# Clearing the semaphores at the end of a stage: SyncE alone, or a fifth on each of the five engines

## The chip, the cores and the metric

The kernel runs on one core of one Trainium2 chip. A core has five engines with a stream of instructions each: TensorE (PE in the views, PEld for its weight loads and its sequencer), VectorE (DVE), ScalarE (ACT), GpSimd (POOL) and SyncE (SP), which has no datapath here and issues DMAs. They are tied together by semaphores alone. The metric is the device time of one execution in microseconds. Everything below is read from one profiled execution of the kernel before and from three timed ones.

## The reference

One decoder layer on x (32 sequences, 64 tokens, 256 channels), 2048 tokens in all:

```
x = x + gated_slot_attention(layernorm(x))        # 16 heads: q,k,v,w projections, short convolutions, decays
x = x + cross_attention(layernorm(x), ctx_1024)   # 16 heads, keys and values from ctx, RMS-normed q and k
x = x + mixture_of_experts(layernorm(x))          # 8 experts, the 2 best of each token, softmaxed gates
```

In the first part the reference runs a scan over tokens with two decaying states per head, Sk and Sv:

```
Sk = Sk * gt + k_t (x) bw ;  Sv = Sv * gt + bw (x) v_t ;  a = softmax(q_t Sk * SCALE) ;  o_t = a Sv
```

The kernel computes it in matrix form, pair of sequences by pair, and returns the layer's output.

## The kernel before, in words

`decoder_layer` puts five blocks one behind the other. In a block each engine has its own written-out order, made by hand, with waits on semaphores between the engines; at the end of a block all five meet in a barrier.

1. `gsa_block`: the attention with decays. 64 units (4 groups of 512 tokens by 16 heads), software-pipelined over four units, three products of split numbers for each projection (L480). It ends with `far_flag`, an integer that says whether any decay was too steep for this form.
2. `gsa_general_block`: the same attention computed without that restriction. Every engine loads `far_flag` (L1070) and jumps over its whole body when it is 0 (L1071). In the profiled execution it jumped.
3. `cross_prep_block`: layernorm, turned copies of x and ctx, high and low halves of the cross-attention's weights. SyncE issues its loads, `ctx_all` first (L1357).
4. `cross_block`: cross-attention, 64 units in a loop.
5. `experts_block`: gates and experts, unrolled; SyncE stores one pair of sequences at a time (L1900) and waits for the last store.

The semaphores of a stage come from `stage_semaphores` (L81), which notes each in the list `used`. When the stage is left, a block of its own clears them, one instruction for each semaphore, and that block ends with a barrier as all blocks do. There are three such places:

- behind `gsa_general_block`, its 6 semaphores;
- directly behind that, the 103 of `gsa_block`;
- behind `experts_block`, at the end of the program, the 91 that blocks 3 to 5 share.

In the barrier (its instructions carry the line of the block that ends, L92 for the clearing blocks) ACT, DVE, PE and SP each run a DRAIN that counts up one semaphore; POOL waits for four counts and then raises a second semaphore, on which the others wait in an EVENT_SEMAPHORE. An engine whose part of a block is empty goes straight to its DRAIN.

At the start of `gsa_block` the function `prime` (L199 is the line that its instructions carry) raises semaphores by a constant, one instruction for each, on PE, ACT, DVE and POOL. These rows are used below.

Of the kernel before, what the change touches and what calls it, by code (L numbers as in the profile page):

```python
# [79 lines left out]
@contextmanager  # L80
def stage_semaphores(nc):  # L81


    with ExitStack() as ctx:
        used = []

        def sem(name):
            used.append(ctx.enter_context(nc.semaphore(name)))
            return used[-1]

        yield sem
        with nc.Block() as block:  # L92
            @block.sync
            def _(sp):
                for s in used:
                    sp.sem_clear(s)


def gsa_block(nc, sems, ins, x_view, x_all, xT_all, f1T, g1T, beta, Wo, cst, consts, far_flag):
# [2172 lines left out]
```

## Time and profile before

| | us |
|---|---|
| timed runs, median of 3 (lowest, highest) | 1687.03 (1684.32, 1688.88) |
| profiled execution, its device time | 1686.59 |
| profiled execution, first to last instruction (span) | 1684.8 |
| PE busy | 1573.7 (93%) |
| DVE busy | 1372.9 (81%) |
| ACT busy | 1224.8 (73%) |
| POOL busy | 716.6 (43%) |

Busy time counts work of the engines' datapaths; instructions of the sequencers (semaphores, branches, clears, DRAIN) are not in it, so a stretch in which only these run shows as idle on all engines. A "q" behind an engine's name in a row marks its sequencer. The span runs from the first instruction to the last, the clears and the barrier at the end included.

### The profile page before, as it was taken

What the parts mean: (1) busy time and instruction counts of PE and PEld (TensorE: products, weight loads), DVE (VectorE), ACT (ScalarE), POOL (GpSimd) and SP (SyncE); (2) the same over time, 40 slices, a digit from 0 to 9 for tenths busy, and PEclk for the clock granted to TensorE, in tenths of its full rate; (3) what the DMA queues carried; (4) which work ended last, traced back from release to release, by engine and by line L of the source; (5) the groups of instructions that cost most, each with busy time, mean ns of one, the idle gap of its engine ahead of it and who ended that gap; (6) DMA issues with size and microseconds to landing.
All of it is one profiled execution on the core that took longest, in us unless ns stands there. A gap on an engine that the chain in (4) does not pass through costs nothing. (4 is left out here: it accounts for less than half of the span.)

```text
span 1684.8 us, 39516 instructions
## 1 busy us (share of the span) xinstructions
PE 1573.7 (93%) x13863; PEld 1289.2 (77%) x13867; DVE 1372.9 (81%) x2432; ACT 1224.8 (73%) x3987; POOL 716.6 (43%) x1078
## 2 busy tenths in 40 slices
PE   6789999999999999999999998279999999997997
PEld 3568888878888878888888886258888888886786
DVE  4769999989999999999999996436776776775776
ACT  2569999989999989999999996156666666664210
POOL 3246666666666666666666664131101011110210
PEclk8899999999999999999999999579999999999899
DMA  4001111111101111111101110320000000000000
GB/s 144 32 19 46 47 47 47 36 43 47 47 32 47 47 47 32 47 47 47 48 32 47 47 47 1 128 98 2 1 0 0 0 0 0 0 0 1 13 19 19
DMA packets 16235, 59.31 MB, mean 35 GB/s; under 512 B 2104, under 2 KB 6336, under 8 KB 15168
## 3 DMA queue, kind: packets, MB, share of 16 engines
q1 hardware_dynamic: 16192, 58.76, 10.4%
q8 instruction: 24, 0.39, 0.1%
q14 instruction: 19, 0.16, 0.0%
HBM read 56.66 MB, written 2.10 MB: 35 GB/s over the span
## 5 line engine op out<-in xcount | busy, mean ns | idle before, releaser
L480 PE MATMUL bank<-x_high,w_high 128*128 (+1 forms) x512 | 228.0, 445 | 11.4 <-POOL w_low L325 11.1
L480 PE MATMUL bank<-x_high,w_low 128*128 (+1 forms) x512 | 204.1, 399 | 0.0
L480 PE MATMUL bank<-x_low,w_high 128*128 (+1 forms) x512 | 203.2, 397 | 0.0
L325 POOL TENSOR_TENSOR w_low<-head_weights,w_high 128x1024 fp32r<-128x1024 f32 x64 | 153.5, 2398 | 5.1
L847 DVE SCALAR_TENSOR_TENSOR k_chan<-bank,head_weights,k_chan 128x504 f32<-128x504 f32 (+2 forms) x192 | 139.9, 729 | 3.9 <-ACT k_chan L676 1.6
L335 POOL CAST o_high<-o_chan 128x512 fp32r<-128x512 f32 x64 | 39.1, 612 | 243.7 <-DVE o_chan L881 243.7
L847 DVE SCALAR_TENSOR_TENSOR w_chan<-bank,head_weights,w_chan 128x504 f32<-128x504 f32 (+2 forms) x192 | 139.2, 725 | 4.1 <-ACT w_chan L676 4.1
L847 DVE SCALAR_TENSOR_TENSOR q_chan<-bank,head_weights,q_chan 128x504 f32<-128x504 f32 (+2 forms) x192 | 139.3, 725 | 2.1 <-ACT q_chan L676 1.9
L847 DVE SCALAR_TENSOR_TENSOR v_chan<-bank,head_weights,v_chan 128x504 f32<-128x504 f32 (+2 forms) x192 | 138.3, 720 | 0.1
L480 PEld LDWEIGHTS bank<-x_high,w_high 128*128 128x128 f32 x512 | 98.5, 192 | 27.1 <-issue 13.4
L480 PEld LDWEIGHTS bank<-x_high,w_low 128*128 128x128 f32 x512 | 97.8, 191 | 23.2
L1725 ACT CAST x_pc_high<-x_bank 128x256 fp32r<-128x256 f32 x64 | 23.9, 373 | 124.6 <-PE x_bank L1661 124.6
L480 PEld LDWEIGHTS bank<-x_low,w_high 128*128 128x128 f32 x512 | 98.9, 193 | 12.3 <-issue 0.2
L536 PE MATMUL outacc<-Wo_high,o_high 128*128 128x256 f32 x256 | 97.8, 382 | 4.5 <-POOL o_low L343 4.5
L701 ACT ACTIVATE probs<-bank,nmax 128x128 f32<-128x128 f32 x256 | 90.7, 367 | 6.6 <-DVE nmax L869 2.0
L1571 POOL COPY x_ctxg<-ctx_all 128x128 f32 (+1 forms) x16 | 4.7, 292 | 203.6 <-PE x_bank L1667 203.6
L1772 DVE COPY x_q_chan<-x_bank 128x512 f32<-128x512 f32 x64 | 44.4, 693 | 54.4 <-PE x_bank L1623 54.2
L753 ACT ACTIVATE osq<-bank 128x128 f32<-128x128 f32 x256 | 67.4, 278 | 21.7 <-PE bank L579 21.7
L772 ACT ACT_TABLE_LOAD x64 | 82.1, 1283 | 1.1
L778 ACT ACT_TABLE_LOAD x64 | 82.1, 1283 | 1.1
L2106 DVE SCALAR_TENSOR_TENSOR x_all<-e_y,e_gates,x_all 128x256 f32<-128x256 f32 x128 | 61.8, 483 | 25.9 <-PE e_y L1968 22.0
L1776 DVE TENSOR_TENSOR x_k_tok<-x_bank,x_rr 128x512 f32<-128x512 f32 x64 | 44.3, 692 | 47.3 <-ACT x_rr L1717 47.3
(249 smaller groups left out, 5397.3 us busy)
## 6 DMA issues: line engine op xcount, KB each, us to landing
head_weights<-in_w_heads SPq DMA_DIRECT2D x64, 648.5 KB, 3.9
x_all<-in_x SPq DMA_DIRECT2D x4, 512.0 KB, 8.6
Wo<-in_Wo SPq DMA_DIRECT2D x1, 2048.0 KB, 11.3
prep_raw<-in_xWq SPq DMA_DIRECT2D x2, 1024.0 KB, 6.9
prep_Wo<-in_xWo SPq DMA_DIRECT2D x2, 1024.0 KB, 9.7
experts<-in_experts SPq DMA_DIRECT2D x1, 2048.0 KB
out<-x_all SPq DMA_DIRECT2D x16, 128.0 KB, 1.7
prep_raw<-in_xWk SPq DMA_DIRECT2D x1, 1024.0 KB, 8.6
```

The lines of the kernel that those rows point to most:

```text
L325: pool.tensor_tensor(w_low[par][:], hw[par][:, 0:W_F2], w_high[par][:], ALU.subtract).then_inc(S["w_low_s"], 1)
L335: pool.tensor_copy(o_high[:], o_chan[:]).then_inc(S["o_high_s"], 1)
L480: last = pe.matmul(bank[:], weights[par][:, cols], inputs[:, turn, kk, :], start=(kk + i == 0), stop=(kk == KH - 1 and i == 2))
L536: last = pe.matmul(outacc[p // 2][:, p % 2, :], pc(o_part, p), Wo_part[:], start=False, stop=False, skip_group_check=True)
L701: last = act.activation(pc(probs, p), pc(bank1, p), ACT.Exp, bias=nmax[:, p:p + 1], accum_out=Z[:, p:p + 1])
L753: last = act.activation(pc(osq, p), pc(bank2, p), ACT.Square, accum_out=ssq[:, p:p + 1])
L772: act.preload_act_table_set("silu_and_others")
L778: act.preload_act_table_set("natural_log_exp_and_others")
L847: dve.scalar_tensor_tensor(out=d3[:, :, shift:T], in0=x3[:, :, 0:T - shift], scalar=weights[:, c:c + 1], in1=d3[:, :, shift:T], op0=ALU.mu ...
L1772: dve.tensor_copy(q[:], bank2[:]).then_inc(S["q_s"], 1)
L1776: dve.tensor_tensor(heads(k_tok), heads(bank0), over(rr[:, 0:QH], P), ALU.mult).then_inc(S["k_tok_s"], 1)
L2106: dve.scalar_tensor_tensor(out=xp, in0=y[n % RING][:, e, :], scalar=gates[g % 2][:, p, which:which + 1], in1=xp, op0=ALU.mult, op1=ALU.add ...
```

## The change

`stage_semaphores` clears the same semaphores. The list is dealt out in turn: SyncE takes every fifth from the first, ScalarE from the second, VectorE from the third, GpSimd from the fourth, TensorE from the fifth. Nothing else differs.

```diff
         with nc.Block() as block:
             @block.sync
             def _(sp):
-                for s in used:
+                for s in used[0::5]:
                     sp.sem_clear(s)
+
+            @block.scalar
+            def _(act):
+                for s in used[1::5]:
+                    act.sem_clear(s)
+
+            @block.vector
+            def _(dve):
+                for s in used[2::5]:
+                    dve.sem_clear(s)
+
+            @block.gpsimd
+            def _(pool):
+                for s in used[3::5]:
+                    pool.sem_clear(s)
+
+            @block.tensor
+            def _(pe):
+                for s in used[4::5]:
+                    pe.sem_clear(s)
```

SyncE's instructions before, from the clearing of the general block's semaphores to the first loads of the next block. L96 is a clear (named ISA), L1357 and L1358 are the first loads of `cross_prep_block`; DRAINs and waits are not listed.

```order
L96 ISA x6
L92 UNCONDITIONAL_BRANCH
L93 UNCONDITIONAL_BRANCH
L96 ISA x103
L92 UNCONDITIONAL_BRANCH
L1355 UNCONDITIONAL_BRANCH
L1357 DMA ctx_all<-in_ctx 128x16x128
L1358 DMA prep_raw<-in_xWk 128x2048
```

The same stretch of SyncE in the changed kernel, whose lines behind L111 stand 20 higher:

```order
L96 ISA x2
L92 UNCONDITIONAL_BRANCH
L93 UNCONDITIONAL_BRANCH
L96 ISA x21
L92 UNCONDITIONAL_BRANCH
L1375 UNCONDITIONAL_BRANCH
L1377 DMA ctx_all<-in_ctx 128x16x128
L1378 DMA prep_raw<-in_xWk 128x2048
```

Of 109 clears ahead of the loads 23 are left on SyncE; the loads stand in the same order.

TensorE before, at the same place: the jump's end (L1071), then the first work of `cross_prep_block`, transposes of ctx (L1380).

```order
L1071 UNCONDITIONAL_BRANCH
L1373 UNCONDITIONAL_BRANCH
L1380 MATMUL prep_ctx_turned<-cst,ctx_all 128x128 x16
L1388 MATMUL prep_turned<-cst,prep_xn 128x128 x32
L1398 MATMUL prep_product<-prep_Wo,prep_WvT 128x256 x16
```

TensorE in the changed kernel; L116 is its clear.

```order
L116 ISA
L92 UNCONDITIONAL_BRANCH
L113 UNCONDITIONAL_BRANCH
L116 ISA x20
L92 UNCONDITIONAL_BRANCH
L1393 UNCONDITIONAL_BRANCH
L1400 MATMUL prep_ctx_turned<-cst,ctx_all 128x128 x16
L1408 MATMUL prep_turned<-cst,prep_xn 128x128 x32
```

TensorE has 1 and 20 clears there that it did not have; ACT and DVE have 1 and 21, POOL 1 and 20. At the end of the program SyncE has 19 in place of 91, the other four 18 each.

## Rows read from the trace of the kernel before

**Rows 1.** Windows by stage: busy time and count of each engine, granted clock, DMA.
```profile
core 0: us, PE busy (x) PEld busy (x) DVE busy (x) ACT busy (x) POOL busy (x), PEclk, DMA share, GB/s
0.00:1063.80 1063.80, 1009.81 (x9095) 829.99 (x9099) 960.48 (x1482) 903.66 (x2457) 633.94 (x921) 0.98 0.14 45
1063.80:1073.31 9.51, 0.00 (x0) 0.00 (x0) 0.00 (x0) 0.00 (x0) 0.00 (x0) 0.50 0.02 4
1073.31:1114.72 41.41, 19.18 (x81) 15.53 (x81) 21.68 (x59) 20.28 (x27) 16.09 (x11) 0.66 0.52 186
1114.72:1128.90 14.18, 10.68 (x42) 7.93 (x42) 2.71 (x5) 6.06 (x37) 2.73 (x8) 0.55 0.30 127
1128.90:1558.20 429.30, 419.42 (x4122) 342.54 (x4118) 299.41 (x684) 278.19 (x1438) 48.71 (x130) 1.00 0.00 0
1558.20:1679.30 121.10, 114.57 (x528) 93.19 (x528) 88.62 (x203) 16.60 (x29) 15.16 (x9) 0.95 0.05 18
1679.30:1684.80 5.50, 0.00 (x0) 0.00 (x0) 0.00 (x0) 0.00 (x0) 0.00 (x0) 0.61 0.00 0
```

**Rows 2.** Line 96 in three stretches: count, ns min/median/max, first and last start.
```profile
L96 SPq EVENT_SEMAPHORE_RANGE_CLEAR  x6: 25/30/39, 1065.9 to 1066.3; - x6
...
L96 SPq EVENT_SEMAPHORE_RANGE_CLEAR  x103: 25/30/49, 1066.5 to 1073.0; - x103
...
L96 SPq EVENT_SEMAPHORE_RANGE_CLEAR  x91: 25/29/30, 1679.3 to 1684.5; - x91
```

**Rows 3.** Line 92, the barriers behind clears 1 to 6 and 7 to 109.
```profile
L92 PEldq DRAIN  x1: 8/8/8, 1066.0 to 1066.0; - x1
L92 SPq DRAIN  x1: 7/7/7, 1066.3 to 1066.3; - x1
...
L92 DVEq DRAIN  x1: 10/10/10, 1066.6 to 1066.6; - x1
L92 PEldq DRAIN  x1: 8/8/8, 1066.6 to 1066.6; - x1
L92 SPq DRAIN  x1: 7/7/7, 1073.0 to 1073.0; - x1
```

**Rows 4.** Line 92, the barrier behind the clears at the end.
```profile
L92 PEldq DRAIN  x1: 13/13/13, 1679.4 to 1679.4; - x1
L92 SPq DRAIN  x1: 7/7/7, 1684.6 to 1684.6; - x1
```

**Rows 5.** Waits from 1063 to 1115 us: us in total, times, longest.
```profile
ACT L1411 <- PE prep_ctx_turned L1380: 27.6, 1, 27.6
PE prep_ctx_turned L1380 <- DMA ctx_all<-in_ctx: 16.6, 1, 16.6
DVE prep_eps L1430 <- PEq L92: 9.5, 1, 9.5
```

**Rows 6.** Line 1357, the first load behind the barrier.
```profile
L1357 SPq DMA_DIRECT2D ctx_all<-in_ctx x1: 866/866/866, 1073.3 to 1073.3; - x1
...
DMA to landing us min/median/max: 6.6/6.6/6.6
```

**Rows 7.** Line 199, the raising of semaphores at the program's start.
```profile
L199 DVEq EVENT_SEMAPHORE  x22: 21/21/21, 0.8 to 2.7; - x22
L199 ACTq EVENT_SEMAPHORE  x19: 17/17/17, 0.7 to 2.0; - x19
L199 PEldq EVENT_SEMAPHORE  x17: 51/51/51, 0.8 to 3.3; - x17
L199 POOLq EVENT_SEMAPHORE  x16: 17/17/17, 0.7 to 1.9; - x16
```

**Rows 8.** Lines 1070, 1071 and 1029: steps of the sequencers at the jump.
```profile
L1070 PEldq SEQ_ASSERT  x1: 32/32/32, 1064.9 to 1064.9; - x1
...
L1071 ACTq COMPARE_BRANCH  x1: 54/54/54, 1064.9 to 1064.9; - x1
L1071 PEldq COMPARE_BRANCH  x1: 362/362/362, 1065.0 to 1065.0; - x1
...
L1029 ACTq DRAIN  x1: 86/86/86, 1065.3 to 1065.3; - x1
```

## The prediction

> **What bounds the kernel now.** Read the windows by stage first [rows 1]. TensorE is busy for 1009.81 of 1063.80 us in the first stage and 419.42 of 429.30 in the cross-attention: there it sets the time, and the change touches nothing. Two stretches have no busy engine at all, 9.51 us between the gated attention and the cross-attention's preparation, 5.50 us at the end. Only sequencers work in them, so the next view is line 96, the clears [rows 2]: 103 start on SyncE between 1066.5 and 1073.0, 91 between 1679.3 and 1684.5. Six more stand ahead of them, from 1065.9 to 1066.3. Then the barriers. In the second one TensorE has drained by 1066.6 and SyncE by 1073.0 [rows 3]; at the end TensorE by 1679.4 and SyncE by 1684.6 [rows 4]. All engines wait for SyncE, 6.4 and 5.2 us, and nothing else is under way. Last the waits show what hangs on it: VectorE's first instruction of the next block waits 9.5 us for the barrier, TensorE waits for the load of ctx, and ScalarE for TensorE [rows 5]; SyncE issues that load at 1073.3, directly behind the barrier [rows 6]. So the stretch is on the path, microsecond by microsecond: all four later stages start from its end. In total 11.8 us (0.2 more with the first six) lie with SyncE alone.
>
> **The change part by part.** Removed from SyncE: 82 of 103 clears, 72 of 91, 4 of 6. Their slot is (1073.0 - 1066.5) / 103 = 0.063 us in the second block and (1684.5 - 1679.3) / 90 = 0.058 at the end [rows 2]. The 25 to 30 ns in the rows are not the price, the distance from start to start is. SyncE's own part becomes 21 x 0.063 = 1.3 and 19 x 0.058 = 1.1 us. No load is moved past another; the same DMAs follow. The branches into and out of the four new bodies are of the kind that SyncE runs around its clears; between its last clear and its drain they leave no more than one slot (last clear 1073.0, drain 1073.0 [rows 2, 3]), so I count them at nothing.
>
> Added: 21, 21, 20, 20 clears on ACT, DVE, POOL, PE in the second block, 18 on each at the end, one on each in the first. These run side by side, and the barrier goes by the slowest. No row shows a clear on another engine than SyncE, so its slot has to be bounded. The nearest rows are the semaphores raised at the start of the program, a run of like instructions on four engines at once [rows 7]: ACT (2.0 - 0.7) / 18 = 0.072 us, POOL (1.9 - 0.7) / 15 = 0.080, DVE (2.7 - 0.8) / 21 = 0.090, PE (3.3 - 0.8) / 16 = 0.156. So TensorE is the slow one, by its sequencer and not by matmuls, and it decides: 20 clears x c against VectorE's 21 x 0.090 = 1.9. From above c is 0.156. A clear touches a semaphore only in its own execution, where a raise also sends an update; a plain step of TensorE's sequencer between the load of the flag and the jump takes from 1064.9 to 1065.0, 0.1 us [rows 8]. From below, PE would clear in SyncE's slot, 0.058. I take c = 0.12, between the plain step and the raise, nearer the first because the clear sends no update.
>
> The sum:
> - second block: SyncE's drain now comes 6.4 us behind TensorE's. Afterwards TensorE's own comes 20 x 0.12 = 2.4 behind that point. Saved 6.4 - 2.4 = 4.0.
> - end of the program: 5.2 - 18 x 0.12 = 5.2 - 2.2 = 3.0 saved.
> - first block: SyncE drains 0.3 behind TensorE [rows 3], afterwards one clear on TensorE, 0.12: 0.2 saved.
> - everything behind the second barrier moves as a whole: the load of ctx, its landing, TensorE, ScalarE and VectorE in the preparation all hang on that barrier [rows 5, 6]. What is late next is the landing of ctx, which also comes 4.0 earlier. Cost 0.
>
> Saved: 7.2 us. The profiled execution took 1686.59 us with a span of 1684.8; from it 1679.4. The span includes the clears at the end, and 1.8 us lie outside it and stay. The median of the three timed runs is 1687.03, 0.4 above the profiled one; from the median the forecast is 1679.8, 0.43% less.
>
> Bounds of the unknown slot. With c = 0.156 the three terms are 3.3, 2.4 and 0.1, together 5.8. With c = 0.058 on TensorE and everywhere, SyncE's and VectorE's 21 decide: 6.4 - 1.2, 5.2 - 1.1 and 0.2, together 9.5. Below zero: if a clear on TensorE cost above 0.3 us, nothing would be left (see the rivals).
>
> A term that the trace only brackets is the granted clock. It stands at 0.50 in the idle stretch (the lower level, 1.2 GHz), 0.66 in the preparation, 0.55 in the first 14.18 us of the cross-attention, and 1.00 from there on [rows 1]. In those 14.18 us TensorE is busy for 10.68 at about half clock; if the rise comes some 3 us sooner or later against the work, that is about 1.5 us either way. The idle time ahead of it shrinks from 9.51 to 5.3, the order of events stays. I take 0 and put 1.5 on either side. The three runs of before are 4.56 us apart, which is this size.
>
> A rule speaks for a larger gain. In the profile SyncE's slot is 0.058 to 0.063 us [rows 2]. The Trainium skill, "Runtime: NRT & Kernel Launch", section "The launch sequence", has the runtime's own reset of semaphores at about 1.5 us for 51 on each engine. That would be 0.03 us apiece on TensorE too, an estimate from that page; by it the clears left would take 0.6 us and the saving would be about 11 us. The trace disagrees for SyncE by a factor of two and shows nothing for the others.
>
> **The rivals.**
>
> *Supply of instructions.* The clears now stand directly behind a jump over the general block on all engines. The jump itself cost: TensorE's branch lasts 362 ns against 54 on ScalarE, and ScalarE's next instruction starts at 1065.3 after a branch at 1064.9 [rows 8]. SyncE's slot, 0.063 there against 0.058 at the end, over 103 clears leaves 0.5 us that a stall among them would explain. If TensorE meets such a stall of 0.4 to 0.5 us in its 20 clears and again in its 18, 7.2 shrinks to about 6.2, and with c = 0.156 from 5.8 to 4.8: 1682.2. Against: at the end SyncE's 91 run with no sign of one, and before the change the engines had long drained while they waited, so only the first few instructions are at risk. The same skill page, section "Instruction fetch mechanics", says that a taken branch to outside the fetched window forces a fetch and a stall; the slow branch agrees.
>
> *TensorE clears as fast as SyncE* (c = 0.058): saves 9.5, 1677.5. For it: clears carry no update. Against: every row of TensorE's sequencer is slower than the same on ScalarE, 51 against 17 ns [rows 7].
>
> *The clears serialise.* If all engines clear through one port at one per 0.058 us, 103 take as long from five engines as from one: saved 0, 1687.0. Against: in the first microseconds four engines raise semaphores side by side, 74 between 0.7 and 3.3, with no engine's pace broken [rows 7].
>
> *The end does not count.* If the timed figure ended before the last clears, 4.2 remain: 1682.8. Against: the profiled time is 1.8 us above a span that contains them.
>
> *Slower.* The mechanism: a clear on TensorE is dear. It decides from 6.4 / 20 = 0.32 us in the second block and 5.2 / 18 = 0.29 at the end. At 0.4 us, two and a half times a raise, the two blocks cost 8.0 + 7.2 = 15.2 where 11.6 were, the kernel is 3.6 slower: 1690.6. For it: TensorE's semaphore instruction is three times as long as the others'. Against: three times SyncE's slot of 0.058 is 0.17, far from 0.3.
>
> **How the numbers follow.** The forecast (c from 0.1 to 0.156, no stall or one, saved 5.8 to 8.0): 65%. TensorE as fast as SyncE: 10%. Stalls in both places: 9%. The end does not count: 4%. Serialised, or no gain for another reason: 7%. Dear clears, slower: 5%. About 0.3% (5.1 us) is what a measurement of this kernel can tell from no change. Of the forecast and the fast case 72 of 75 points clear it after a scatter of about 1.5 us; of the stalls 4 of 9. That makes 0.76 faster; slower takes its 0.05; 0.19 remain for the same. The range for 8 in 10 goes from 9.5 saved with a microsecond of scatter, 1676.6, to the case of stalls with the same, 1683.2. The next case, no gain at 1687.0, is left out.
>
> **What would show it.** Two empty stretches of about 5.3 and 2.6 us in place of 9.51 and 5.50. Clears on five engines; in the barriers behind them TensorE's drain last, 2.0 to 3.1 us behind the barrier ahead, SyncE's 1.1 to 1.8. The distance from start to start of TensorE's clears is the number c; if it is above 0.16 or another engine drains last, that step was wrong. The load of ctx should be issued about 4.2 us sooner, with 6.6 us until it lands, as before [rows 6], and the stages of 1063.80, 429.30 and 121.10 us keep their length within a microsecond. The prediction is wrong if the drains come together at the old times, or if the stages behind move by more than the barrier does.

## The result, and the profile after

The changed kernel takes 1679.82 us (median of 9 runs, 1674.61 to 1682.38); the kernel before, run beside it, 1687.03 (median of 9, 1681.99 to 1689.37). The ratio is 0.996, 95% interval 0.995 to 0.997: 6.7 us less, between 5 and 8.4. The forecast was 1679.8. That the medians agree with it to a few hundredths of a microsecond is luck: the nine runs of the changed kernel are 7.8 us apart.

First the empty stretches, by the windows of the changed kernel (the columns are those of [rows 1]; stretch and length first, then busy time of PE, PEld, DVE, ACT and POOL, the granted clock, DMA share and GB/s):

```profile
0.00:1062.69 1062.69, 1008.00 (x9095) 828.97 (x9099) 961.48 (x1482) 903.63 (x2457) 633.89 (x921) 0.98 0.14 45
1062.69:1068.12 5.43, 0.00 (x0) 0.00 (x0) 0.00 (x0) 0.00 (x0) 0.00 (x0) 0.50 0.02 8
...
1675.97:1678.50 2.53, 0.00 (x0) 0.00 (x0) 0.00 (x0) 0.00 (x0) 0.00 (x0) 0.50 0.01 3
```

The 9.51 us without a busy engine have become 5.43, and the 5.50 at the end 2.53 [rows 1]. That is 4.1 and 3.0 us, 7.1 together.

Then the clears and the barrier behind them. These are lines 96 to 116 and line 92 of the changed kernel in the second block (count, ns min/median/max, first and last start); they answer to [rows 2, 3]:

```profile
L96 SPq EVENT_SEMAPHORE_RANGE_CLEAR  x21: 25/30/49, 1065.3 to 1067.1; - x21
L101 ACTq EVENT_SEMAPHORE_RANGE_CLEAR  x21: 41/41/43, 1065.3 to 1066.7; - x21
L106 DVEq EVENT_SEMAPHORE_RANGE_CLEAR  x21: 54/54/54, 1065.4 to 1067.1; - x21
L111 POOLq EVENT_SEMAPHORE_RANGE_CLEAR  x20: 38/38/38, 1065.3 to 1066.5; - x20
L116 PEldq EVENT_SEMAPHORE_RANGE_CLEAR  x20: 56/56/56, 1065.4 to 1067.7; - x20
...
L92 SPq EVENT_SEMAPHORE  x2: 17/17/17, 1065.3 to 1068.0; - x2
...
L92 POOLq DRAIN  x1: 34/34/34, 1066.6 to 1066.6; - x1
L92 ACTq DRAIN  x1: 8/8/8, 1066.8 to 1066.8; - x1
L92 SPq DRAIN  x1: 7/7/7, 1067.1 to 1067.1; - x1
L92 DVEq DRAIN  x1: 10/10/10, 1067.2 to 1067.2; - x1
L92 PEldq DRAIN  x1: 8/8/8, 1067.8 to 1067.8; - x1
```

Five engines start together, and TensorE drains last, 0.6 us behind VectorE. Its clears stand (1067.7 - 1065.4) / 19 = 0.12 us apart. The barriers let SyncE go at 1065.3 and at 1068.0, 2.7 us apart. At the end of the program it is the same picture, again clears and line 92, answering to [rows 4]:

```profile
L96 SPq EVENT_SEMAPHORE_RANGE_CLEAR  x19: 25/29/30, 1676.0 to 1677.1; - x19
L101 ACTq EVENT_SEMAPHORE_RANGE_CLEAR  x18: 41/41/43, 1676.0 to 1677.5; - x18
...
L116 PEldq EVENT_SEMAPHORE_RANGE_CLEAR  x18: 56/56/56, 1676.1 to 1678.1; - x18
...
L92 PEldq DRAIN  x1: 13/13/13, 1678.3 to 1678.3; - x1
```

The load behind the barrier, line 1377 of the changed kernel, answers to [rows 6], and the wait for it to [rows 5]:

```profile
L1377 SPq DMA_DIRECT2D ctx_all<-in_ctx x1: 870/870/870, 1068.1 to 1068.1; - x1
...
DMA to landing us min/median/max: 6.2/6.2/6.2
```

```profile
ACT L1431 <- PE prep_ctx_turned L1400: 23.1, 1, 23.1
...
PE prep_ctx_turned L1400 <- DMA ctx_all<-in_ctx: 12.2, 1, 12.2
```

TensorE's wait for ctx falls from 16.6 to 12.2 us and ScalarE's for TensorE from 27.6 to 23.1: the block behind the barrier moved as a whole, by 4.4 us, of which 0.4 come from the faster landing; over all ten profiles of this document ctx lands in 6.1 to 6.9 us, so that part is scatter.

The profiled executions as a whole, cut where SyncE is released from each barrier (us, from the records of the two traces):

| stretch | before | after | difference |
|---|---|---|---|
| gated attention, to its barrier | 1063.34 | 1062.22 | -1.12 |
| jump over the general block | 1.86 | 1.86 | 0 |
| first clearing block | 0.60 | 0.52 | -0.08 |
| second clearing block | 6.70 | 2.72 | -3.98 |
| preparation | 38.81 | 38.40 | -0.41 |
| cross-attention | 446.13 | 446.78 | +0.65 |
| experts | 121.14 | 122.80 | +1.66 |
| clears at the end | 5.44 | 2.46 | -2.98 |

The clearing blocks gave 7.04 us. The other stages add 0.8 in this pair of profiles, which makes a span shorter by 6.3 (1684.8 to 1678.5); the experiments tell whether that is the change's doing.

### The profile page after: what moved, and what is told of

Its sections match the earlier page's. It is cut to its first block and busy times, and to the rows that moved or that the text cites. A ratio compares the mean times of both kernels' runs of the same rounds, so it can differ in the third digit from the quotient of the medians.

```text
span 1678.5 us, 39516 instructions
## 1 busy us (share of the span) xinstructions
PE 1571.0 (94%) x13863; PEld 1287.5 (77%) x13867; DVE 1374.1 (82%) x2432; ACT 1224.7 (73%) x3987; POOL 716.2 (43%) x1078
## 5 line engine op out<-in xcount | busy, mean ns | idle before, releaser
L500 PE MATMUL bank<-x_high,w_high 128*128 (+1 forms) x512 | 227.8, 445 | 11.5 <-POOL w_low L345 11.2
L500 PEld LDWEIGHTS bank<-x_low,w_high 128*128 128x128 f32 x512 | 98.7, 193 | 12.2 <-issue 0.2
```

The costliest lines, as they stand in the source:

```text
L500: last = pe.matmul(bank[:], weights[par][:, cols], inputs[:, turn, kk, :], start=(kk + i == 0), stop=(kk == KH - 1 and i == 2))
```

## The experiments

**The fifths only behind the gated attention (first_only), and only at the end (end_only).** `stage_semaphores` gets an argument, `spread`. This edit and those below are against the kernel before.

```diff
-                for s in used:
+                for s in (used[0::5] if spread else used):
                     sp.sem_clear(s)
+            if spread:
+                ...the four other engines' parts, as in the changed kernel
...
-            sems = stage.enter_context(stage_semaphores(nc))
+            sems = stage.enter_context(stage_semaphores(nc, True))     # last stage: False; end_only: the other way round
```

> The fifths only at the two places behind the gated attention; at the end of the program SyncE clears all 91 alone. My theory (the barrier goes by the slowest engine's count times its own slot, 0.117 us on TensorE): barrier to barrier 2.7 us in the second block where 6.70 stood, 5.4 at the end as before, so about 4.1 us less than before. Rival (the clears and branches put into the streams shift the later code and make later stages slower, as the experts' stage of the changed kernel was 1.7 us longer than before): the experts' stage is again about 122.8 us instead of 121.1, and the net gain is 2.4 us or less.

> The fifths only at the end of the program; the two places behind the gated attention by SyncE alone. My theory: 2.5 us at the end where 5.44 stood, so 3.0 us less than before. Rival 1 (the clears at the end do not count in the timed figure): no change. Rival 2 (shifted code makes later stages slower): here no stage has anything added ahead of it, so the experts' stage stays at 121.1 us and the whole 3.0 show.

Measured: first_only 0.9977 of before (0.9967 to 0.9988), 3.9 us less of 1686.33; end_only 0.9982 (0.9973 to 0.9990), 3.0 us less. The two parts add up to 0.41%, the whole change has 0.40%. So both terms of the sum are real in the timed figure, and the rival that the end does not count falls. The trace of first_only, line 92 in the second block, then lines 96 and 92 at the end:

```profile
L92 PEldq DRAIN  x1: 8/8/8, 1069.4 to 1069.4; - x1
...
L96 SPq EVENT_SEMAPHORE_RANGE_CLEAR  x91: 25/30/31, 1673.7 to 1679.3; - x91
...
L92 SPq DRAIN  x1: 7/7/7, 1679.4 to 1679.4; - x1
```

Between the barriers lie 2.73 us in the second block, as expected, and 5.90 at the end, 0.46 more than the 5.44 expected: the same 91 clears, one of which starts 0.42 us behind the one ahead of it where 0.06 is usual. By these stretches first_only should save 0.15 + 3.97 - 0.46 = 3.7. The experts' stage took 121.17 us in it and 121.15 in end_only, so the code added ahead of it does not lengthen it.

**TensorE alone clears everything (pe_alone).**

```diff
-            @block.sync
-            def _(sp):
+            @block.tensor
+            def _(pe):
                 for s in used:
-                    sp.sem_clear(s)
+                    pe.sem_clear(s)
```

> TensorE alone clears all, in all three places. My theory (the slot of a clear, 0.117 us, is TensorE's own and does not depend on the others clearing beside it): 103 x 0.117 + 0.35 = 12.4 us where 6.70 stood, 91 x 0.117 + 0.35 = 11.0 where 5.44 stood, 0.45 more at the first six: about 11.7 us slower than before. Rival (the five engines share a way to the semaphores, and TensorE's slot of 0.117 is partly a wait for the others): its slot falls, at 0.08 us the kernel is 4 us slower, at 0.058 about the same as before.

Measured: 1.0070 (1.0052 to 1.0089), 11.8 us more. Line 96 and line 92 of its trace at the end:

```profile
L96 PEldq EVENT_SEMAPHORE_RANGE_CLEAR  x91: 56/56/56, 1689.1 to 1699.8; - x91
...
L92 PEldq DRAIN  x1: 13/13/13, 1699.9 to 1699.9; - x1
```

(1699.8 - 1689.1) / 90 = 0.119 us from clear to clear with no other engine clearing, and each lasts 56 ns as in the changed kernel. The slot is TensorE's own, and SyncE's median at the end is 0.058 by the records, both alone (before) and beside the four others (the changed kernel): the rival of a shared way falls. The stretches between barriers were 1.09, 12.64 and 11.13 us, in sum 12.1 more than before where 11.7 were expected.

**SyncE alone, one range for each stage (range).**

```diff
+        numbers = sorted(s.num for s in used)
+        assert numbers == list(range(numbers[0], numbers[-1] + 1))
         with nc.Block() as block:
             @block.sync
             def _(sp):
-                for s in used:
-                    sp.sem_clear(s)
+                sp.sem_clear(range(numbers[0], numbers[-1] + 1))
```

> SyncE alone, with one instruction for each stage that clears the whole range of its semaphore numbers, in place of one for each semaphore. My theory (the time is the number of instructions times the slot): barrier to barrier about 0.35 us at each of the three places where 0.60, 6.70 and 5.44 stood, so 11.6 us less than before, about 0.7% and 4.5 us below the changed kernel. Rival (a range costs by its length, 0.03 us for each number, the time in which the instruction runs): 3.1 and 2.7 us for the long ones, only 6 to 6.5 us less than before.

Measured: 0.9916 (0.9900 to 0.9931), 14 us less (11.6 to 16.9); median 1673.57. Line 97 of its trace in both blocks behind the gated attention (6 semaphores in 43 ns, then 103 in 199) and at the end, then the windows over both empty stretches:

```profile
L97 SPq EVENT_SEMAPHORE_RANGE_CLEAR  x2: 43/121/199, 1066.6 to 1066.9; - x2
...
L97 SPq EVENT_SEMAPHORE_RANGE_CLEAR  x1: 183/183/183, 1673.2 to 1673.2; - x1
```

```profile
1064.50:1067.35 2.85, 0.00 (x0) 0.00 (x0) 0.00 (x0) 0.00 (x0) 0.00 (x0) 0.50 0.04 11
1673.12:1673.65 0.53, 0.00 (x0) 0.00 (x0) 0.00 (x0) 0.00 (x0) 0.00 (x0) 1.00 0.00 0
```

103 semaphores take 0.199 us in one instruction and 91 take 0.183, 0.002 apiece, against 0.058 for an instruction each; the rival of 0.03 for each number falls. From barrier to barrier there are 0.33, 0.45 and 0.46 us, in sum 11.5 less than before. The difference of the medians, 12.8, is near that; the ratio's interval begins at 11.6, and its middle, 14, is more than the trace accounts for. Two of the six runs, 1669.4 and 1669.7 us, had a mean granted clock of 0.973 where the other four had 0.968 to 0.970, so a part of it may be the clock and not the clears; that is not shown.

**The fifths again, a quarter on four engines (no_pe), shares by pace (weighted), and the range with one block less (range_merged), beside each other on one chip.** For no_pe the slices are `used[0::4]` to `used[3::4]` on SyncE, ScalarE, VectorE and GpSimd. The other two:

```diff
+        at = [0] + [round(len(used) * n / 103) for n in (26, 49, 72, 90, 103)]
+        part = [used[a:b] for a, b in zip(at, at[1:])]      # SyncE, GpSimd, ScalarE, VectorE, TensorE
...
-                for s in used:
+                for s in part[0]:
                     sp.sem_clear(s)
+            ...part[1] to part[4] on the four others
```

For range_merged, on top of the edit of range:

```diff
-            with stage_semaphores(nc) as general_sems:
-                gsa_general_block(nc, general_sems, ins["w_heads"], ins["tables"], x_all, x_view, xT_all, f1T, g1T,
-                                  beta[:], Wo, (ident, span, causal), far_flag)
+            gsa_general_block(nc, sems, ins["w_heads"], ins["tables"], x_all, x_view, xT_all, f1T, g1T,
+                              beta[:], Wo, (ident, span, causal), far_flag)
```

> The changed kernel itself, beside the next three on one chip. My theory: 2.7 and 2.5 us between the barriers again, 7 us less than before; the experts' stage at 121.1 us, since its 122.8 in the first profile was scatter. Rival (the shifted code costs 1.7 us there): 122.8 again.

> A quarter on each of SyncE, ScalarE, VectorE and GpSimd, none on TensorE. My theory (the slowest engine's count times its slot decides): VectorE is last with 26 x 0.083 = 2.2 us, barrier to barrier 2.45 and 2.25 us where the fifths took 2.72 and 2.46; about 7.5 us less than before. Rival (fewer instructions on each engine is what counts): 26 take longer than 20, 0.4 us worse than the fifths.

> All five engines, but each with a number in proportion to its pace: of 103 SyncE 26, GpSimd 23, ScalarE 23, VectorE 18, TensorE 13; of 91 in the same shares. My theory: all end together after 1.5 us, barrier to barrier 1.85 and 1.65 us at best; SyncE's stall of 0.45 us at its 13th clear behind the jump now shows, since nobody else is later: 2.25 in the second block, 1.65 at the end. About 8.3 us less than before. Rival (the stall was hidden because it belongs to no engine in particular, or is gone with another share): 1.85 in the second block.

> As the kernel with one range clear for each stage, and the six semaphores of the general block belong to the stage around it, so two clearing blocks become one. My theory: one barrier less, 0.33 us; about 11.9 us less than before, not to be told from the range kernel by time. In the trace one stretch of 0.45 us between the barriers where 0.33 and 0.45 stood. Rival: the branches and code that went away change the stages behind by more than that.

| kernel | ratio to before (95%) | stretches between barriers, us | their sum against before, us |
|---|---|---|---|
| fifths_again | 0.9959 (0.9945 to 0.9973) | 0.52, 2.72, 2.46 | -7.0 |
| no_pe | 0.9960 (0.9946 to 0.9974) | 0.39, 2.47, 2.23 | -7.7 |
| weighted | 0.9962 (0.9948 to 0.9975) | 0.52, 2.32, 1.94 | -8.0 |
| range_merged | 0.9932 (0.9919 to 0.9946) | 0.48, 0.46 | -11.8 |

By time the first three can't be told apart, and range_merged can't be told from range; their intervals overlap. What the shares of the engines do to the stretches is shown by the traces alone. In no_pe TensorE drains first and VectorE last, lines 106 and 92 in the second block:

```profile
L106 DVEq EVENT_SEMAPHORE_RANGE_CLEAR  x26: 54/54/56, 1066.6 to 1068.7; - x26
...
L92 PEldq DRAIN  x1: 8/8/8, 1066.6 to 1066.6; - x1
...
L92 DVEq DRAIN  x1: 10/10/10, 1068.8 to 1068.8; - x1
```

VectorE takes 26 x 0.083 = 2.2 us and the stretch is 2.47: more clears on each of the four, and yet shorter by 0.25, since the slowest engine is gone. In weighted four engines end together and SyncE does not; lines 98 and 94 in the second block:

```profile
L98 SPq EVENT_SEMAPHORE_RANGE_CLEAR  x26: 25/30/49, 1068.6 to 1070.7; - x26
...
L94 DVEq DRAIN  x1: 10/10/10, 1070.2 to 1070.2; - x1
L94 PEldq DRAIN  x1: 8/8/8, 1070.3 to 1070.3; - x1
L94 SPq DRAIN  x1: 7/7/7, 1070.7 to 1070.7; - x1
```

SyncE's 26 clears at 0.058 would have been through 0.5 us sooner. Most of that is one pause of 0.48 us from start to start. It stands in the records of this kernel, of the changed one and of the one before alike, behind the 13th clear after the jump: behind 6 and 7 before, behind 2 and 11 in the others. Line 96 in the second block, ahead of the pause and behind it, in the kernel before:

```profile
L96 SPq EVENT_SEMAPHORE_RANGE_CLEAR  x7: 25/31/49, 1066.5 to 1067.0; - x7
...
L96 SPq EVENT_SEMAPHORE_RANGE_CLEAR  x96: 25/30/31, 1067.5 to 1073.0; - x96
```

and in the changed kernel:

```profile
L96 SPq EVENT_SEMAPHORE_RANGE_CLEAR  x11: 25/30/49, 1065.3 to 1066.0; - x11
...
L96 SPq EVENT_SEMAPHORE_RANGE_CLEAR  x10: 25/30/31, 1066.5 to 1067.1; - x10
```

So it belongs to the place in SyncE's stream, not to the moment or to the clears of the others. The expected 2.25 for the second block came as 2.32. At the end 1.65 was expected and 1.94 measured: there ScalarE pauses for 0.35 us behind the 15th of its 21 clears and drains last. In the changed kernel the same pause stands in its rows (ScalarE's last clear at 1677.5, although 18 at 0.066 end at 1677.2), hidden behind TensorE. This one keeps its place too: counted from the start of the program it lies behind ScalarE's 39th clear in the changed kernel (22 and 17), in no_pe (28 and 11) and in weighted (24 and 15).

## Why the prediction was right, and where single steps missed

**The path.** Right. What lies between the barriers comes back one for one, as far as the interval of 5 to 8.4 can tell: 7.0 us less there, 6.7 by the ratio.

**TensorE decides, with c between a plain step and a raise.** Right: 0.12 taken, 0.117 measured from start to start (0.12 with its pauses). The range of c, 0.1 to 0.156, came from rows; that the value taken inside it was off by only 0.003 was fortunate. The order of the engines was that of [rows 7] but for the two fastest: ScalarE 0.066, GpSimd 0.064, VectorE 0.083. Each is below its raise in [rows 7] (0.072, 0.080, 0.090, 0.156), as the text had argued from the missing update; that the update is the cause was not tested.

**The three terms.** 4.0 forecast for the second block and 3.98 found, 3.0 for the end and 2.98 found. The first block was mis-sized: 0.2 forecast, 0.08 found, since the stretch went only from 0.60 to 0.52. The forecast gave TensorE one slot of 0.12 there, but in the changed kernel its drain starts 0.20 us behind its clear. In first_only, with the same instructions at this place, it is 0.12, and the stretch is 0.45: the forecast's sum holds there, and the other 0.08 is a short pause that it had no term for. SyncE's slot of 0.063 in the second block was not a slot either: the clears stand 0.058 apart there too, and the pauses make the rest.

**The landing of ctx is next, at no cost.** Right; it landed in 6.2 us where 6.6 had stood, which is within its scatter.

**Supply of instructions.** The rival named a real thing on the wrong engine. The 0.5 us that it found missing in SyncE's 103 clears is for the most part the pause behind the 13th. It is there after the change too, on SyncE in the second block and on ScalarE at the end; TensorE's longest in the changed kernel's two long blocks is 0.06 us over its slot. So the term cost the changed kernel nearly nothing, and it set the end in `weighted`. What the pauses wait for stays open: the runs show that they keep their place in the stream. The Trainium skill, "Runtime: NRT & Kernel Launch", section "Instruction fetch mechanics", says that a taken branch to a target outside the window already fetched stalls until it is fetched. SyncE's pause behind the jump fits that, but no fetch was seen with it.

**A larger gain by the price of a reset.** The measurement decides against it: 0.058 to 0.117 us for a single clear, and 7 us saved. About 11.5 came only from other instructions, those with ranges. The estimate of 0.03 us for a clear and 11 us saved had been worked out from what the Trainium skill, "Runtime: NRT & Kernel Launch", section "The launch sequence", gives for the runtime's reset of 51 semaphores on each engine, about 1.5 us.

**The stages behind keep their length within a microsecond.** Missed in the profiled execution: the experts took 1.66 us longer and the first stage 1.12 less. The same kernel's second profile (fifths_again) has 121.11 for the experts, so the rival that shifted code costs 1.7 us there falls. The windows of the first profile, the last 106 us of the experts' stage, then two stretches around the beginning of those:

```profile
1570.00:1675.97 105.97, 102.83 (x482) 83.45 (x481) 75.83 (x181) 8.59 (x18) 7.62 (x6) 0.98 0.06 20
...
1563.20:1570.10 6.90, 3.84 (x19) 2.62 (x18) 6.59 (x14) 0.80 (x2) 3.23 (x2) 0.99 0.00 0
1570.10:1573.50 3.40, 3.40 (x10) 2.63 (x9) 3.26 (x9) 0.00 (x0) 0.00 (x0) 0.50 0.00 0
```

The second profile, its last 104 us of that stage, then from the clock's rise to the end of the stage:

```profile
1567.00:1671.43 104.43, 101.30 (x482) 82.47 (x482) 75.75 (x182) 8.59 (x18) 7.63 (x6) 1.00 0.06 21
...
1563.20:1671.43 108.23, 103.38 (x492) 83.65 (x490) 79.24 (x192) 9.39 (x20) 7.96 (x7) 1.00 0.06 20
```

With the same 482 matmuls the first was busy 1.5 us longer. Its clock had risen by 1563.20, with TensorE busy for 3.84 of the next 6.90 us, and then it fell back to the lower level, 1.2 GHz, for 3.40 us in which TensorE had work throughout. In the second profile the clock stayed at the upper level from its rise on. In the ten profiles this stage took 121.11 to 121.17 us eight times and 122.75 to 122.80 twice (the changed kernel and no_pe), and those two alone have such a fall. The cross-attention took 444.5 us (three profiles), 446.1 (three) or 446.8 to 447.1 (four); the last four alone have a fall of 3.4 us near its end. The bound of 1.5 us for the clock was about its size for the experts, and too small for the cross-attention, whose profiles are 2.6 us apart.

The first stage lay between 1061.7 and 1066.2 with unchanged code, and the forecast had no term for it. That scatter arises at its start: the 501st record of a TensorE instruction starts at 119.6 to 123.7 us, and from there to the barrier all ten profiles take 942.8 to 943.3. What differs at the start stays open.

## What to carry to other kernels

Work of the sequencers has no busy time in a profile: look for stretches in which nobody is busy, count the instructions in them, and multiply by the distance from start to start, not by the duration in the row. Where such work is shared out, the barrier goes by count times slot of the slowest engine. A clear took TensorE 0.117 us and SyncE 0.058, so equal shares were not equal times. Before sharing out repeated instructions, ask whether one can do them all: one clear over a range of numbers gave 0.7 to 0.8% where the sharing gave 0.4%.

## What the runs showed that was not expected

- A clear over a range costs little more for each further semaphore: 0.043 us for 6, 0.183 for 91, 0.199 for 103 by their rows, which is (0.199 - 0.043) / 97 = 0.0016 us apiece. The whole block took 0.33 to 0.46 us with its barrier.
- SyncE pauses for 0.48 us behind its 13th clear after the jump in every kernel in which it has that many there. Another pause, of 0.35 to 0.44 us from start to start, turned up at the end of the program, on VectorE in end_only, on SyncE in first_only, and on ScalarE, behind its 39th clear each time, in the changed kernel, no_pe and weighted. So which engine pauses among its last clears goes with what stands ahead of them in the streams.
